# The ternary feed-forward layer: five chunks of the last batch move to VectorE, six blocks of products move ahead of a row of scales, and one pass over w2 moves to ScalarE

## The diff under test

In the last batch (chunks 112 to 127) VectorE makes every third chunk (the third, sixth, ... fifteenth: five of 16), both the multiplication and the rounding; POOL and ScalarE make the other eleven. Around the last row of scales, TensorE runs the second products of chunks 105 to 110 ahead of `up_row` and that of chunk 111 right behind it; ScalarE rounds chunks 110 and 111 ahead of its copy of the row, and VectorE's `add` of batch 6 moves from step 138 to step 135. In the first batch the first of w2's three ternary passes goes to ScalarE in two halves of 128x4096, in steps 10 and 12, and VectorE makes the second pass in step 13 and the third in step 15.

```diff
...
     ROUND_LAG = UP_LAG + 3
     SECOND_LAG = UP_LAG + 5
     STEPS = N + SECOND_LAG
+    LAST = N - HC
+    W1_STEPS = 4
     FULL = 127.0
     SMALLEST = 1e-5
 
...
         ones = sb("ones", [P, P])
         whole = sb("whole", [P, 1])
         back = sb("back", [P, 1])
+        magic = sb("magic", [P, 1])
         ident_16 = sb("ident_16", [P, P], F16)
         ones_16 = sb("ones_16", [P, P], F16)
         minus = sb("minus", [P, P], F16)
...
         tops_made = sem("tops_made"); tops_flipped = sem("tops_flipped"); wide2_made = sem("wide2_made")
         row2_ready = sem("row2_ready"); row2_copied = sem("row2_copied")
         scaled_up = sem("scaled_up"); rounded = sem("rounded")
+        late_scaled = sem("late_scaled"); late_rounded = sem("late_rounded")
+        w2_whole = sem("w2_whole")
         hq_used = sem("hq_used"); out_added = sem("out_added")
         row_zeroed = sem("row_zeroed")
         steps = sem("steps"); norm_steps = sem("norm_steps")
...
         def split(step):
 
             return divmod(step, HC)
+
+        def on_dve(n):
+
+            return n >= LAST and (n - LAST) % 3 == 2
+
+        def others(n):
+
+            return n + 1 if n < LAST else n + 1 - (n - LAST + 1) // 3
 
         @block.sync
         def _(sp):
...
             nc.gpsimd.memset(ones[:, :], 1.0).then_inc(zeroed, 1)
             nc.gpsimd.memset(whole[:, :], WHOLE).then_inc(zeroed, 1)
             nc.gpsimd.memset(back[:, :], -OFFSET).then_inc(zeroed, 1)
+            nc.gpsimd.memset(magic[:, :], MAGIC).then_inc(zeroed, 1)
             nc.gpsimd.tensor_copy(ident_16[:, :], core.ident[:, :]).then_inc(zeroed, 1)
             nc.gpsimd.memset(ones_16[:, :], 1.0).then_inc(zeroed, 1)
             nc.gpsimd.memset(minus[:, :], -OFFSET / P).then_inc(zeroed, 1)
...
                     nc.gpsimd.tensor_tensor(y[:, step % BUF, :], y[:, step % BUF, :], side[:, step % BUF, :], ALU.add
                                             ).then_inc(right_added, 1)
                 n = step - UP_LAG
-                if 0 <= n < N:
+                if 0 <= n < N and not on_dve(n):
                     if n % HC == 0:
                         pool.wait_ge(row2_copied, n // HC + 1)
                     nc.gpsimd.tensor_tensor(chunk(n), chunk(n), up2_row[:, :], ALU.mult).then_inc(scaled_up, 1)
...
                     for i in range(TPS):
                         at_least(pe, out_added, TPS * (b - 1) + i + 1)
                         nc.tensor.matmul(out[i][:, :], minus[:, :], w2_sums[:, :], start=True, stop=False)
-                pe.wait_ge(rounded, n + 1)
+                if on_dve(n):
+                    pe.wait_ge(late_rounded, (n - LAST) // 3 + 1)
+                else:
+                    pe.wait_ge(rounded, others(n))
                 for i in range(TPS):
                     last = nc.tensor.matmul(out[i][:, :], chunk_low(n)[:, i * P:(i + 1) * P], w2[:, j, :],
                                             start=False, stop=(j == HC - 1))
                 last.then_inc(hq_used, 1)
 
-            pe.wait_ge(zeroed, 6)
+            pe.wait_ge(zeroed, 7)
             weight_sums(0)
             pe.wait_ge(weights_made, 1)
             scales_row(0)
...
                     if j == 3:
                         flip_tops(b - 1)
                     if j == 4:
+                        if b == B:
+                            for n in range(N + 4 - SECOND_LAG, LAST - 1):
+                                second(n)
                         up_row(b - 1)
+                        if b == B:
+                            second(LAST - 1)
                 if b + 1 < B:
                     if j == 8:
                         scales_row(b + 1)
...
                                                        stop=(c == HC - 1))
                     if j == 4:
                         column_sums.then_inc(columns_ready, 1)
-                if 0 <= step - SECOND_LAG < N:
+                if 0 <= step - SECOND_LAG < N and not N + 4 - SECOND_LAG <= step - SECOND_LAG < LAST:
                     second(step - SECOND_LAG)
 
         @block.scalar
...
                                      accum_out=sums[:, i, half:half + 1]).then_inc(half_summed, 1)
 
             sum_half(0, 1, w1_in, w1)
-            act.wait_ge(zeroed, 3)
+            act.wait_ge(zeroed, 4)
             act.wait_ge(steps, NORM_STEPS)
             for i in range(TPS):
                 normed(0, i)
...
 
             def round_up(n):
 
-                act.wait_ge(scaled_up, n + 1)
+                act.wait_ge(scaled_up, others(n))
                 nc.scalar.activation(chunk(n), chunk(n), ACT.Identity, bias=whole[:, :]).then_inc(rounded, 1)
 
             def copy_up_row(b):
...
                 b, j = split(step)
                 if step + 2 < N:
                     taps(step + 2)
-                if 0 <= step - ROUND_LAG < N:
+                if 0 <= step - ROUND_LAG < N and step - ROUND_LAG not in (LAST - 2, LAST - 1) and not on_dve(step - ROUND_LAG):
                     round_up(step - ROUND_LAG)
+                if step == N + 6:
+                    for n in range(LAST - 2, LAST):
+                        round_up(n)
                 if j == 6 and 1 <= b <= B:
                     copy_up_row(b - 1)
                 if 1 <= step <= N:
...
                         copy_front(b + 1, j // 11)
                 if b == 0 and j in (1, 3):
                     sum_half(1, j // 2, w2_in, w2)
+                if b == 0 and j in (10, 12):
+                    n = HC * D // 2
+                    part = raw[1][:, (j - 10) // 2 * n:((j - 10) // 2 + 1) * n]
+                    act.wait_ge(steps, NORM_STEPS + W1_STEPS + 2)
+                    nc.scalar.activation(part, part, ACT.Identity, bias=magic[:, :], scale=inv_mean[:, 1:2]
+                                         ).then_inc(w2_whole, 1)
                 if b == 1 and j == 6:
                     act.wait_ge(columns_ready, 1)
                     nc.scalar.activation(w2_sums[:, :], out[0][:, :], ACT.Copy).then_inc(columns_copied, 1)
...
 
             def ternary(i, part, weights):
 
-                if part == 0:
+                if part == 0 and i == 1:
+                    dve.wait_ge(w2_whole, 2)
+                elif part == 0:
                     chain(nc.vector.tensor_scalar(raw[i], raw[i], inv_mean[:, i:i + 1], MAGIC, ALU.mult, ALU.add))
                 elif part == 1:
                     chain(nc.vector.tensor_scalar(raw[i], raw[i], MAGIC, 1.0, ALU.subtract, ALU.min))
...
             for part in range(3):
                 ternary(0, part, w1)
             scales(0)
-            dve.wait_ge(zeroed, 8)
+            dve.wait_ge(zeroed, 9)
 
             def scale_down(n):
                 b = n // HC
...
                 t = TPS * b + i
                 nc.vector.scalar_tensor_tensor(core.x[:, t, :], out[i][:, :], down2[:, i:i + 1], core.x[:, t, :],
                                                ALU.mult, ALU.add).then_inc(out_added, 1)
+
+            def late(n):
+
+                k = (n - LAST) // 3 + 1
+                dve.wait_ge(row2_copied, B)
+                nc.vector.tensor_tensor(chunk(n), chunk(n), up2_row[:, :], ALU.mult).then_inc(late_scaled, 1)
+                dve.wait_ge(late_scaled, k)
+                nc.vector.tensor_scalar(chunk(n), chunk(n), WHOLE, None, ALU.add).then_inc(late_rounded, 1)
 
             def moments(t):
 
...
                 if j == 5 and b + 1 < B:
                     scales(b + 1)
                 if b >= 2:
-                    if j == 10:
+                    if j == (7 if b == B else 10):
                         dve.wait_ge(hq_used, HC * (b - 1))
                         for i in range(TPS):
                             add(b - 2, i)
+                    if on_dve(step - UP_LAG):
+                        late(step - UP_LAG)
                     if j in (11, 12, 13, 15):
                         moments(TPS * (b - 2) + (11, 12, 13, 15).index(j))
                 if b == 0:
                     if j == 8:
                         mean_of(1)
-                    if j in (9, 11, 13):
-                        ternary(1, (j - 9) // 2, w2)
+                    if j == 13:
+                        ternary(1, 0, w2)
+                        ternary(1, 1, w2)
+                    if j == 15:
+                        ternary(1, 2, w2)
                 if b < B:
                     if j == 8:
                         largest(b, 0)
```

## What the kernel has to compute

```python
def act_quant(x):
    scale = 127.0 / jnp.clip(jnp.max(jnp.abs(x), axis=-1, keepdims=True), 1e-05)
    return jnp.clip(jnp.round(x * scale), -128, 127) / scale
def weight_quant(w):
    scale = 1.0 / jnp.clip(jnp.mean(jnp.abs(w)), 1e-05)
    return jnp.clip(jnp.round(w * scale), -1, 1) / scale
...
h = bit_linear(x, w1)                      # 512 -> 2048
h = depthwise_conv1d(h.transpose(0, 2, 1), conv_w, conv_b)   # 3 taps along the tokens
h = h.transpose(0, 2, 1)
h = jax.nn.silu(h)
return bit_linear(h, w2)                   # 2048 -> 512
...
x = x + _L0_xattn_ref(...)
x = x + _L0_ffn_ref(_layernorm(x, axis=-1), ...)
x = x + _L1_xattn_ref(...)
x = x + _L1_ffn_ref(...)                   # a mixture of 8 experts
```

## The kernel as it stood

| | before |
|---|---|
| median of 3 runs | 2684.64 us (2681.94 to 2688.44) |
| profiled execution: time, span | 2679.7 us, 2677.9 us |
| TensorE busy (share of the span) | 2300.3 us (86%) |
| VectorE busy | 1520.6 us (57%) |
| ScalarE busy | 1033.7 us (39%) |
| POOL busy | 1204.0 us (45%) |
| mean granted TensorE clock | 0.927 of full speed |

### Profiler output for the unedited kernel

How to read it: one execution, slowest core, us unless ns; L and a number is a source line. 1 busy time by engine, 2 the same in 40 slices (tenths; PEclk the granted TensorE clock), 3 DMA queues, 4 the chain that set the end, 5 groups by cost and what they waited for, 6 DMA issues and landing times.

```text
span 2677.9 us, 43105 instructions
## 1 busy us (share of the span) xinstructions
PE 2300.3 (86%) x14790; PEld 1166.9 (44%) x14791; DVE 1520.6 (57%) x2400; ACT 1033.7 (39%) x1628; POOL 1204.0 (45%) x1011
## 2 busy tenths in 40 slices
PE   8799993576676679999997599999999999999990
PEld 5466651233333235555553244444444444444440
DVE  4599876988889557778878622232323322332226
ACT  2355546798988544555554111111111111111110
POOL 0344431687878723455558650060634603361205
PEclk9799996788888779999998799999999999999995
DMA  6400005333545734455455462363545634554537
GB/s 244 149 1 2 2 1 193 130 130 148 196 174 191 269 78 75 94 123 113 105 131 147 135 153 63 67 166 65 139 111 142 157 67 106 125 145 120 127 67 275
DMA packets 475069, 329.62 MB, mean 123 GB/s; under 512 B 382362, under 2 KB 385434, under 8 KB 474426
## 3 DMA queue, kind: packets, MB, share of 16 engines
q1 hardware_dynamic: 451898, 248.15, 34.7%
q0 software_dynamic: 23040, 79.72, 9.4%
HBM read 101.77 MB, written 136.64 MB: 89 GB/s over the span
## 4 chain that ended last, share of the span: by engine, by line
PE 53%; DVE 6%; issue 2%; ACT 2%; POOL 1%; DMA 1%; POOLq 0%; SPq 0%; ACTq 0%; DVEq 0%
PE e_gate_up L2213 27%; PE e_out L2226 14%; PE a_ring L989 5%; PE a_out L1035 5%; DVE a_run L1342 1%; DVE weights L1242 1%; PE a_ring L945 1%; DVE a_top L1249 1%; PE a_ring L1023 1%; ACT a_xn L1087 0%; DVE a_total L1262 0%; PE a_scores L1006 0%; ACT weights L1115 0%; DMA e_mid_t<-e_mid_parts 0%; POOL sorted_x L891 0%
## 5 line engine op out<-in xcount | busy, mean ns | idle before, releaser
L2213 PE MATMUL e_gate_up<-weights,keys 128*128 x3408 | 749.1, 380 | 12.6 <-DMA keys<-sorted_x 12.6
L2277 DVE TENSOR_TENSOR e_mid<-e_gate,e_gate_up 128x512 f32<-128x512 f32 x142 | 97.6, 687 | 761.0 <-ACT e_gate L2252 761.0
L2213 PEld LDWEIGHTS e_gate_up<-weights,keys 128*128 128x128 bf16 x3408 | 333.5, 98 | 416.5 <-issue 15.4
L2226 PE MATMUL e_out<-weights,e_mid_t 128*128 x1704 | 379.4, 379 | 3.7 <-DMA e_mid_t<-e_mid_parts 2.8
L2252 ACT ACTIVATE e_gate<-e_gate_up 128x512 f32<-128x512 f32 x142 | 84.8, 597 | 640.0 <-PE e_gate_up L2213 640.0
L2226 PEld LDWEIGHTS e_out<-weights,e_mid_t 128*128 128x128 bf16 x1704 | 166.5, 98 | 205.4 <-issue 5.3
L1573 POOL TENSOR_TENSOR f_y<-f_y,f_side 128x512 f32<-128x512 f32 x128 | 186.8, 1459 | 140.9 <-DVE f_y L1856 140.9
L2111 POOL TENSOR_TENSOR e_token<-e_token 1x1 f32<-1x1 f32 x6 | 1.1, 183 | 505.1 <-PE e_out L2226 505.1
L1635 PE MATMUL f_product<-f_xq_t,f_w 128*128 128x512 bf16 x512 | 157.0, 439 | 59.3 <-DVE f_padded L1851 54.4
L2118 POOL TENSOR_TENSOR weights<-raw_weights,weights 128x1024 bf16<-128x1024 f32 x88 | 189.6, 2154 | 7.4
L1035 PE MATMUL a_out<-weights 128*128 128x512 bf16 x768 | 180.9, 395 | 2.3 <-DVE x L1268 2.3
(11 more groups left out here) (303 smaller groups left out, 3894.6 us busy)
## 6 DMA issues: line engine op xcount, KB each, us to landing
sorted_x<-f_zero_row SPq DMA_DIRECT2D x8, 8448.0 KB, 24.7
raw_weights<-in_w POOLq DMA_DIRECT2D x88, 512.0 KB, 4.2
sorted_y<-f_zero_row SPq DMA_DIRECT2D x1, 18176.0 KB, 72.3
sorted_y<-e_y_rows SPq DMA_DIRECT2D x71, 256.0 KB, 2.2
x<-in_x SPq DMA_DIRECT2D x4, 2048.0 KB, 21.3
out<-x SPq DMA_DIRECT2D x32, 256.0 KB, 4.7
hidden<-in_w_t SPq DMA_DIRECT2D x1, 4096.0 KB, 16.6
f_second_hidden<-in_w_t SPq DMA_DIRECT2D x1, 4096.0 KB, 13.7
```

The costliest lines, as they stand in the source:

```text
L2213: last = nc.tensor.matmul(gate_up[half][:, part, :], x_t[:, u, a, k, :], plan.weights13[:, bass.ds(expert % 2, 1), b, k, col:col + 512], s ...
L2226: last = nc.tensor.matmul(out[:, :], mid_t[:, u, j // (MC // 2), a, j % (MC // 2), :], plan.weights2[:, bass.ds(expert % 2, 1), b, j, :], ...
L2277: nc.vector.tensor_tensor(mid[:, half, :], gate[:, half, :], gate_up[half][:, 1, :], ALU.mult).then_inc(mid_made, 1)
```

## Expected

The prediction took TensorE, not POOL, to set the time at the feed-forward stage's end, and ScalarE to be full in the first batch. Its sum was 2684.6 - 3.1 + 5.6 = 2687 us, range 2680 to 2693.

## On the chip

Change in run time: +0.47%.

The change makes the program slower. The median went from 2681.03 us to 2693.6 us (8 runs of each), a ratio of 1.0047 with a 95% interval of 1.0031 to 1.0063, that is 8 to 17 us on 2681. A second comparison of the same two programs gave 1.0025 (1.0011 to 1.0039), 3 to 10.5 us.

What follows compares the result with a forecast made beforehand.

Steps and rivals of the forecast that it cites:

- second term: End of the feed-forward stage: products ahead of the row of scales fill TensorE's wait, a gain of about 3 us (3.1).
- two terms: Feed-forward stage: a loss of 5.6 us in the first batch and a gain of 3.1 us at the stage's end.
- strongest way to the other side: First batch: ScalarE's halves fit its waits, VectorE's pass is saved whole; with the end's gain, about 2677 us.
- faster rate: Stage's end: with products ahead, TensorE's row of scales and products run faster; chunk 111 ends near 899.9, not 903.1.
- would cost the end nothing: Stage's end: POOL's row comes about 3 us later without loss, with eleven chunks left, 13.9 us, and VectorE free.

## Afterwards

### Why the prediction was wrong

**The main cause.** Both places at which the change acts lose, and the second had been expected to gain: VectorE's five chunks of the last batch hold TensorE. The feed-forward stage takes 531.52 us instead of 524.58 (530.74 in a second trace). About 3.9 us of that is lost in the first batch, by ScalarE's pass over w2, and 3.0 us at the end. The forecast was 2687 us, with a loss of 5.6 us in the first batch and a gain of 3.1 at the end, on the 2684.6 us that three runs of the kernel before had given; eight runs gave 2681.03, so it is luck that the forecast lay that much nearer to the time measured. Measured was 2693.6 us against 2681.03, and 2689.39 against 2681.17 in a second comparison: the second term had the wrong sign. With the two terms as measured the sum is a loss of 6.9 us; of the 13.1 us between the two profiled executions the other 6.2 us stand ahead of the stage and behind it, where the change touches nothing.

**The first batch: right in kind, a little too large.** A flip is the moment at which a batch's chunks are made and TensorE turns their largest values; times of the new trace are set back here by the 2.05 us that its stage begins later. The forecast was that ScalarE, with two halves of 3.6 us and its own work, would be busy to about 489.6 us and keep VectorE waiting, so that VectorE's second pass would end 1.2 us later than its third pass had ended before, with a third pass of 4.42 us still to come: 5.6 us. The halves took 3.78 and 3.79 us, ScalarE stood idle nowhere in these steps, and VectorE waited 2.12 us for the second half and began its second pass at 488.92 us (490.97 in its own trace). That pass ended 0.45 us later than the third pass before, not 1.2. Of the 4.42 us still to come, 0.94 us went into a wait for TensorE that VectorE had had later in the batch. The sum of these rows, 0.45 + 4.42 - 0.94, is 3.9 us, and the first flip came 3.9 us later than without ScalarE's pass (111.2 against 107.2 us behind the stage's first statistics, means of four and six traces; at the last flip the same means differ by 3.4). With that part of the change alone the kernel ran 2684.34 us against 2680.01, a ratio of 1.0011 (1.0002 to 1.0021). With the two halves left out and VectorE's other passes where the change has them, the first flip came 6.3 us earlier, so the halves are the cost and not the move of the passes.

That run also answers the forecast's strongest way to the other side, that VectorE's pass of 4.48 us is saved whole. With the pass made by nobody, VectorE waits 2.93 us for TensorE in its place, and the first flip comes only 2.3 us earlier than before, not 4.5.

**The end: the order was right.** The forecast read from the rows before that TensorE, not POOL, ended the stage, that products ahead of the row of scales would fill its wait of 2.37 us, and that chunk 111 would end near 899.9 us on the clock of the old trace. It ended at 906.43 in a trace whose last flip came 5.98 us later, so at 900.45. Of the forecast that row and products would run at the faster rate, only the row's part held: it took 1.05 us instead of 2.08, but the 32 products of chunks 104 to 111 took 9.82 us instead of 8.97. With the new order and every third chunk of the last batch made by nobody (VectorE, POOL and ScalarE leave it out, and TensorE takes the chunk before it a second time), the last products began 2.8 us earlier behind the flip, the stretch from the flip to the stage's end took 34.67 us instead of 37.47, and the kernel ran at 0.9986 (0.9976 to 0.9996) of before. So the order's gain of about 3 us was there, but for the making of these chunks.

**The end: the step that failed.** It is the sentence that the later row "would cost the end nothing", since POOL had eleven chunks left, 13.9 us at its rate, and VectorE "is free". VectorE had idle time, but its chunks are neither fast there nor free for POOL. While POOL runs, VectorE's multiplication takes 1.27 to 1.75 us and its rounding 1.40 us; when POOL has finished they take 0.69 and 0.43. POOL takes 1.43 us a chunk instead of 1.26. The first of VectorE's chunks also stands behind four adds of 2.73 us in all, the second behind the scaling of the down row (1.26 us) and the third behind three statistics (1.87 us). TensorE takes its chunks in order and waited 4.0 us for VectorE's rounding, in three waits. With VectorE's five chunks in place (and without two superfluous ones, of which below) the stretch from the last flip to the end took 39.27 us instead of 34.67, a cost of 4.6 us, which is more than the order's 2.8. How much of it is the mutual slowing and how much VectorE's other work was not separated by a run. An estimate from the rows: at 0.69 and 0.43 us the first chunk, begun at 909.11, would have been ready near 910.2, before TensorE came to it near 911.4, so that without the slowing the first wait, of 0.76 us, would not have been there.

The Trainium skill, page "SBUF — State Buffer", section "Who interferes with whom", says that a VectorE instruction with two SBUF inputs contends with a GpSimd instruction that reads SBUF, and that one in a 2-port mode contends with GpSimd so that whoever issues first has the shared pair of ports for the whole instruction. The trace agrees for the multiplication, which has two such inputs (0.69 us alone, up to 1.75 beside POOL). It also shows the one-input rounding held (0.43 and 1.40); in which mode that runs, no run here shows.

**What was not seen in the diff.** VectorE's test for its chunks has no upper bound. Two superfluous chunks follow, for chunks that don't exist, and one lies between the last adds and the last statistics: with the bound put in, the stretch from the last flip to the end fell from 40.48 to 39.27 us. In the trace that chunk is 1.05 us long (930.73 to 931.78). The sum at the end is -2.8 + 4.6 + 1.2 = +3.0 us.

**What stays open.** In the two profiled runs the difference is 13.1 us: 6.9 in the stage, 2.05 ahead of it and 4.1 behind it, where the instructions are the same. The second comparison of the same programs gave a ratio of 1.0025 (6.7 us, between 2.9 and 10.5), with 6.2 us in the stage. The time ahead of the stage lay between 400.6 and 403.9 us in all traces; the two of the whole change are near its upper end, for no reason that they show. Behind it, in the experts' stage, the second copy of rows came 18.2 to 21.9 us after the first in four traces with the superfluous chunks, and 15.8 us in seven without them. But with fourteen small VectorE instructions in the places of VectorE's chunks, and nothing else changed, the third copy came 19.4 us after the second (15.4 before), in a run near the top of its eleven, while the median was not slower (ratio 0.9989, 0.9979 to 1.0). So all five traces with fourteen VectorE instructions more at the stage's end have a delay there, and the six others, one of them with VectorE's five real chunks, have none; these are single traces, and what delays the stage was not found. About 7 us of loss are accounted for in the two stretches (3.9 and 3.0), and the second comparison agrees with that; whether the change also raises the odds of the delay among the experts was not settled.

### What to carry to other kernels

An idle engine isn't a free one: before chunks are moved to it, look up what its instruction takes while its neighbour runs the same kind of work on the same memory, and count that time in the order in which the consumer wants the chunks. A busy stretch may stand in the shadow of a wait, so taking it off an engine is worth only what sticks out of the wait behind it, here about 2.3 of 4.5 us. A long instruction on an engine that serves others by small copies delays what stands behind it, however idle that engine is on average: the copy behind the first half of 3.78 us came 3.7 us later than in the run in which nobody made the pass. And a change of a few microseconds in 2680 can't be read from one trace of each kernel, where stages with the same instructions differ by as much.

### What the runs showed of the hardware

VectorE and POOL slow each other: 128x512 fp32 multiplications take 0.69 us on VectorE when POOL has finished and 1.26 us on POOL without VectorE's chunks, up to 1.75 us and 1.43 us (mean) side by side. VectorE's statistics of the same size, with one input, took 0.69 us or less beside POOL. TensorE, after standing 4.66 us up to the flip, ran its 28 products ahead of the row in 8.79 us (314 ns each), while the last 64 of the stage ran at 218 ns (13.98 us for 64) where no chunk was late; the granted clock was 0.73 of full speed over 894 to 907 us (0.50 up to 900, which is the lower of the two levels, 1.2 GHz) and 1.00 over 907 to 922 us. So the earlier products are partly paid at the lower level. In the experts' stage nearly all later steps repeat to 0.1 us between the kernel before and the kernel after (64 of 70), so that a difference of several microseconds can stand in one place.
